# Rearranging the head of a convolution and LoRA FFN kernel: load order, place of the LoRA product, and one convolution half pulled forward

## The diff under test

Loads: group 0's left half of x, then B and A, then its right half, then W, and group 1's halves without waiting for the moves. The LoRA weights' small load goes ahead of the context weights'. TensorE transposes the context weights and spreads the LoRA weights before the tap-matrix matmuls; the fillers become three matmuls 512 columns wide. VectorE does the bias eviction before the first transposes of x, and transposes B before x's right half; GpSimd makes two copies of `toep` in ScalarE's place.

The first convolution half is put in `ps_y`. Behind it TensorE multiplies the LoRA factors into `ps_conv`; ScalarE copies that product bank by bank to SBUF (in slots of x that are loaded later) and writes group 0's bias into the same banks, on top of which the second half accumulates. ScalarE evicts that half with plain copies. W's transposes go to `ps_y`, where the LoRA product is added. Group 1's first half is convolved before the first FFN row, and its second behind row 2. Declarations of semaphores are cut from the diff.

```diff
     SPLIT_COL = WIN * CHUNKS[1][1] - PAD
-    WARM_UP = 2
+    AHEAD = 5
     LANDED = 16
...
         a_perm = sb("a_perm", [P, L])
-        wnat_t = w_nat
+        lora_t = xp[:, C - KT:C, PAD:PAD + L]
         b_nat = sb("b_nat", [P, SQ // RANK, M // SQ, RANK])
...
+        def evicted(n):
+            return QUADS * (n + 1) - (QUADS if n > 1 else 0)
+
         def conv_banks(g, b):
-            return ps_y if g == 0 and b == 1 else ps_conv
+            return ps_y if g == 0 and b == 0 else ps_conv
...
             sp.dma_start(taps[:], conv_w.rearrange("o c k -> o (c k)")).then_inc(taps_in, LANDED)
-            sp.dma_start(xp[:, 0:CG, PAD:PAD + SPLIT_COL], x[:, 0:CG, 0:SPLIT_COL]).then_inc(x_left_in[0], LANDED)
-            sp.dma_start(xp[:, 0:CG, PAD + SPLIT_COL:PAD + L], x[:, 0:CG, SPLIT_COL:L]).then_inc(x_right_in[0], LANDED)
+            def load_half(g, side):
+                cols = (slice(0, SPLIT_COL), slice(SPLIT_COL, L))[side]
+                sp.dma_start(xp[:, g * CG:(g + 1) * CG, PAD + cols.start:PAD + cols.stop], x[:, g * CG:(g + 1) * CG, cols]
+                             ).then_inc((x_left_in, x_right_in)[side][g], LANDED)
+
+            load_half(0, 0)
             for q in range(QUADS):
...
             sp.dma_start(a_nat[:], lora_a.rearrange("i r l -> (i r) l")).then_inc(a_in, LANDED)
+            load_half(0, 1)
             for t in range(MT):
                 sp.dma_start(w_nat[:, t, :], ffn_w[t * P:(t + 1) * P, :]).then_inc(w_in[t], LANDED)
+            load_half(1, 0)
             sp.dma_start(ffn_bias_rows[:], ffn_bias.rearrange("(a m) -> a m", a=1).to_broadcast([P, M])
                          ).then_inc(ffn_bias_in, LANDED)
-            sp.dma_start(xp[:, CG:2 * CG, PAD:PAD + SPLIT_COL], x[:, CG:2 * CG, 0:SPLIT_COL]
-                         ).then_inc(x_left_in[1], LANDED)
+            load_half(1, 1)
             def move(g, b, channels):
-                sp.wait_ge(conv_ready, QUADS * (HALVES * g + b + 1))
+                if g == 0 and b == 1:
+                    sp.wait_ge(conv_ready_act, QUADS)
+                else:
+                    sp.wait_ge(conv_ready, evicted(HALVES * g + b))
                 for o in channels:
                     wait_for(sp, lo_ready, nth(g - 1, o + 1))
-                    sp.dma_start(ct[b * P // 2:(b + 1) * P // 2, o, :], conv[o:P:CG, b, :, :]).then_inc(ct_in[o], LANDED)
+                    sp.dma_start(ct[b * P // 2:(b + 1) * P // 2, o, :], conv[o:P:CG, b, :, :]).then_inc(ct_in[b][o], LANDED)
...
-            AHEAD = 4
             move(0, 0, range(AHEAD))
...
                     move(0, 0, range(o + AHEAD, o + AHEAD + 1))
-            sp.dma_start(xp[:, CG:2 * CG, PAD + SPLIT_COL:PAD + L], x[:, CG:2 * CG, SPLIT_COL:L]
-                         ).then_inc(x_right_in[1], LANDED)
             for g in range(GROUPS - 1):
...
                                     ).then_inc(diag_ready, 1)
+            pool.wait_ge(toep_dve, 1)
+            for a in (2, 3):
+                repeat_toep(nc.gpsimd.tensor_copy, a).then_inc(toep_pool, 1)
+                pool.wait_ge(toep_pool, a - 1)
             for t in range(0, MT, 2):
...
             act.dma_start(cond_nat[:], cond).then_inc(cond_in, LANDED)
+            act.dma_start(lw_nat[:], lora_weights.rearrange("(i a) -> i a", a=1)).then_inc(lw_in, LANDED)
             act.dma_start(ctxw_nat[:], ctx_w).then_inc(ctxw_in, LANDED)
             act.dma_start(chan_nat[:], chan_bias.rearrange("(g o) -> g o", o=CG)).then_inc(chan_in, LANDED)
-            act.dma_start(lw_nat[:], lora_weights.rearrange("(i a) -> i a", a=1)).then_inc(lw_in, LANDED)
...
             def c_hi(g, o):
-                act.wait_ge(ct_in[o], LANDED * HALVES * (g + 1))
+                for b in range(HALVES):
+                    act.wait_ge(ct_in[b][o], LANDED * (g + 1))
                 wait_for(act, y_ps, nth(g - 1, o + 1))
...
             ).then_inc(cond_t_ready, 1)
-            act.wait_ge(toep_dve, 1)
-            for a in (2, 3):
-                repeat_toep(nc.scalar.copy, a).then_inc(toep_act, 1)
             act.wait_ge(lw_ps, 1)
-            nc.scalar.mul(lw_scaled[:], ps_conv[:, 1, 0:1], LORA_SCALE).then_inc(lw_ready, 1)
+            nc.scalar.mul(lw_scaled[:], ps_conv[:, 3, 0:1], LORA_SCALE).then_inc(lw_ready, 1)
             act.wait_ge(a_in, LANDED)
...
                           ).then_inc(a_perm_ready, 1)
+            act.wait_ge(bias_ready, 1)
+            def take_lora(a):
+                act.wait_ge(lora_ps, a + 1)
+                nc.scalar.copy(lora_t[:, a, :], ps_conv[:, a, :]).then_inc(lora_taken, 1)
+
+            def write_preset(a):
+                act.wait_ge(lora_taken, a + 1)
+                nc.scalar.copy(ps_conv[:, a, :].rearrange("p (w n) -> p w n", n=SQ),
+                               conv_bias[:, 0, a * SQ:(a + 1) * SQ].unsqueeze(1).to_broadcast([P, PER_BANK, SQ])
+                               ).then_inc(preset, 1)
+
+            take_lora(0)
+            for a in range(1, QUADS):
+                take_lora(a)
+                write_preset(a - 1)
+            write_preset(QUADS - 1)
             for t in range(1, MT, 2):
...
                     permute_l(nc.scalar.copy, w_perm[:, t, :], w_nat[:, t, :], lt).then_inc(w_perm_act, 1)
-            for lt in range(KT):
-                act.wait_ge(wnat_ps, lt + 1)
-                nc.scalar.copy(wnat_t[:, lt, :], ps_conv[:, lt, :]).then_inc(wnat_ready, 1)
+            act.wait_ge(conv_ps, HALVES)
+            for a in range(QUADS):
+                nc.scalar.copy(conv[:, 1, :, a * SQ:(a + 1) * SQ],
+                               ps_conv[:, a, :].rearrange("p (w n) -> p w n", n=SQ)).then_inc(conv_ready_act, 1)
             for lt in range(KT):
                 act.wait_ge(weff_ready, lt + 1)
-                nc.scalar.copy(wt_hi[:, lt, :], ps_conv[:, lt, :]).then_inc(wt_hi_ready, 1)
+                nc.scalar.copy(wt_hi[:, lt, :], ps_y[:, lt, :]).then_inc(wt_hi_ready, 1)
                 if lt == KT - 2:
...
             nc.vector.tensor_copy(taps_t[:], ps_y[0:CG * TAPS, 0, 0:C]).then_inc(taps_t_ready, 1)
+            dve.wait_ge(chan_in, LANDED)
+            nc.vector.tensor_copy(chan_wide[:].rearrange("g (r o) -> g r o", o=CG),
+                                  chan_nat[:].unsqueeze(1).to_broadcast([GROUPS, ROWS, CG])).then_inc(chan_wide_ready, 1)
             dve.wait_ge(toep_ps, 1)
...
             repeat_toep(nc.vector.tensor_copy, 1).then_inc(toep_dve, 1)
+            dve.wait_ge(chan_ps, 1)
+            nc.vector.tensor_copy(chan_rows[:], ps_y[:, 0, C:C + GROUPS]).then_inc(chan_rows_ready, 1)
+            dve.wait_ge(bias_ps, 1)
+            dve.wait_ge(chan_rows_ready, 1)
+            nc.vector.tensor_tensor(conv_bias[:], ps_y[:, 3, :].rearrange("p (g n) -> p g n", g=GROUPS),
+                                    chan_rows[:].unsqueeze(2).to_broadcast([P, GROUPS, N]), ALU.add
+                                    ).then_inc(bias_ready, 1)
...
                 banks = conv_banks(g, b)
-                wait_for(dve, hi_ready, nth(g, 0))
+                if g == 1 and b == 0:
+                    for o in range(CG):
+                        dve.wait_ge(ct_in[0][o], LANDED)
+                else:
+                    wait_for(dve, hi_ready, nth(g, 0))
                 dve.wait_ge(conv_ps, HALVES * g + b + 1)
...
-            dve.wait_ge(chan_in, LANDED)
-            nc.vector.tensor_copy(chan_wide[:].rearrange("g (r o) -> g r o", o=CG),
-                                  chan_nat[:].unsqueeze(1).to_broadcast([GROUPS, ROWS, CG])).then_inc(chan_wide_ready, 1)
             turn(0, 0)
             turn(0, 1)
-            dve.wait_ge(chan_ps, 1)
-            nc.vector.tensor_copy(chan_rows[:], ps_y[:, 0, C:C + GROUPS]).then_inc(chan_rows_ready, 1)
-            dve.wait_ge(bias_ps, 1)
-            dve.wait_ge(chan_rows_ready, 1)
-            nc.vector.tensor_tensor(conv_bias[:], ps_y[:, 3, :].rearrange("p (g n) -> p g n", g=GROUPS),
-                                    chan_rows[:].unsqueeze(2).to_broadcast([P, GROUPS, N]), ALU.add
-                                    ).then_inc(bias_ready, 1)
-
-            turn(0, 2)
-            turn(0, 3)
             dve.wait_ge(b_in, LANDED * QUADS)
...
                                 b_nat[:].rearrange("j i k r -> j k i r")).then_inc(bt_ready, 1)
+            turn(0, 2)
+            turn(0, 3)
             dve.wait_ge(bias_ready, 1)
             conv_evict(0, 0)
-            conv_evict(0, 1)
+            turn(1, 0)
+            turn(1, 1)
             for lt in range(KT):
-                dve.wait_ge(wnat_ready, lt + 1)
-                dve.wait_ge(lora_ps, lt + 1)
-                nc.vector.tensor_tensor(ps_conv[:, lt, :], wnat_t[:, lt, :], ps_y[:, lt, :], ALU.add
+                dve.wait_ge(lora_taken, lt + 1)
+                dve.wait_ge(wnat_ps, lt + 1)
+                nc.vector.tensor_tensor(ps_y[:, lt, :], ps_y[:, lt, :], lora_t[:, lt, :], ALU.add
                                         ).then_inc(weff_ready, 1)
```

(94 more changed lines are left out.)

## The program it belongs to

```python
# x: (128, 32, 512); conv: 32 channels in 4 groups, 9 taps, padding 4
out = lax.conv_general_dilated(x, weight, window_strides=(1,), padding=[(4, 4)],
                               dimension_numbers=('NCH', 'OIH', 'NCH'), feature_group_count=4)
c = out + einsum('nd,od->no', cond, c_weight)[:, :, None] + bias[None, :, None]
# ffn over the last axis, W: (512, 512), 8 LoRA pairs of rank 16, SCALE = 2
h = einsum('bsd,nrd->nbsr', c, lora_A)
lora_out = einsum('nbsr,nor->bso', h, lora_B * (SCALE * lora_weights)[:, None, None])
return x + einsum('bsd,od->bso', c, W) + ffn_bias + lora_out
```

## Baseline

| | |
|---|---|
| time, median of 3 runs | 139.62 us (139.34 to 140.24) |
| the profiled execution's own time, and its span | 139.49 us, 137.7 us |
| TensorE busy | 132.2 us (96%) |
| VectorE, ScalarE, GpSimd busy | 69.5, 31.4, 81.8 us |
| `ctxw_nat` landed, first convolution matmul | 5.56 us, 11.61 us |
| TensorE's second convolution half ended | 19.05 us |
| LoRA product ended | 24.40 us |
| first FFN matmul; second FFN row began | 25.52 us; 28.90 us |
| 24 tap-matrix matmuls; their eviction | 1.49 us; 0.55 us |
| channel-bias product, LoRA-weight product | 0.51 us each |
| 4 `wt_lo` evictions on VectorE; one `wt_hi` on ScalarE | 2.48 us; 0.59 us |
| one move `ct<-conv`, issue to landing | 2.5 us |
| `cond_nat` landed after its issue | 2.0 us |
| second convolution half, 96 matmuls | 3.17 us |
| granted TensorE clock, all slices | full |

### One profiled run, no edit

How to read it: one execution, slowest core, us unless ns; L and a number is a source line. 1 busy time by engine, 2 the same in 40 slices (tenths; PEclk the granted TensorE clock), 3 DMA queues, 4 the chain that set the end, 5 groups by cost and what they waited for, 6 DMA issues and landing times.

```text
span 137.7 us, 2969 instructions
## 1 busy us (share of the span) xinstructions
PE 132.2 (96%) x1243; PEld 95.6 (69%) x1243; DVE 69.5 (50%) x101; ACT 31.4 (23%) x59; POOL 81.8 (59%) x63
## 2 busy tenths in 40 slices
PE   5999999699999999999999999999999999999992
PEld 4885664387486588885674888864856888888891
DVE  3379488954882352397532822793725332223231
ACT  2523809753000007060000045300000193000000
POOL 2001930599999998779994039969970089900000
PEclk9999999999999999999999999999999999999999
DMA  4999936889999829999046575730087488033052
GB/s 55 329 317 344 368 111 152 211 201 325 288 400 243 265 74 231 335 327 396 33 102 167 193 182 142 293 151 8 21 201 231 104 205 310 23 130 152 5 199 105
DMA packets 17334, 27.30 MB, mean 198 GB/s; under 512 B 1672, under 2 KB 6440, under 8 KB 17320
## 3 DMA queue, kind: packets, MB, share of 16 engines
q1 hardware_dynamic: 15024, 22.82, 54.9%
q10 hardware_dynamic: 2296, 4.28, 9.8%
HBM read 10.31 MB, written 8.39 MB: 136 GB/s over the span
## 4 chain that ended last, share of the span: by engine, by line
PE 92%; DMA 3%; DVE 2%; issue 0%; ACTq 0%; DVEq 0%
PE ps_y L465 64%; PE ps_conv L453 18%; DMA ctxw_nat<-in_L_cond_c_weight_dram 3%; PE ps_y L532 3%; PE ps_y L453 2%; PE ps_conv L478 2%; DVE wt_lo L413 2%; PE ps_y L503 1%; PE ps_conv L525 1%; DVE ps_conv L409 1%; PE ps_y L499 0%; PE ps_conv L508 0%; DVE xp L438 0%; ACTq L277 0%; PE ps_conv L496 0%
## 5 line engine op out<-in xcount | busy, mean ns | idle before, releaser
L254 POOL TENSOR_TENSOR ct_lo<-ct,ct_hi 128x512 fp32r<-128x512 f32 x32 | 40.5, 1298 | 25.4 <-ACT ct_hi L289 25.4
L383 DVE TENSOR_TENSOR xp<-ps_y,xp 128x512 f32<-128x512 f32 x31 | 21.2, 684 | 40.6 <-PE ps_y L465 40.6
L249 POOL TENSOR_TENSOR xp<-xp,ffn_bias_rows 128x1024 f32<-128x1024 f32 x16 | 37.9, 2401 | 1.3 <-DVE xt L362 1.3
L465 PE MATMUL ps_y<-wt_hi,ct_hi 128*128 128x512 f32 (+1 forms) x132 | 35.4, 390 | 1.1 <-ACT ct_hi L289 1.1
L289 ACT CAST ct_hi<-ct 128x512 fp32r<-128x512 f32 x32 | 19.6, 621 | 70.1 <-DMA ct<-conv 69.3
L465 PE MATMUL ps_y<-wt_lo,ct_hi 128*128 128x512 f32 (+1 forms) x132 | 34.9, 385 | 0.1
L465 PE MATMUL ps_y<-wt_hi,ct_lo 128*128 128x512 f32 (+1 forms) x132 | 34.5, 383 | 0.0
L465 PEld LDWEIGHTS ps_y<-wt_hi,ct_hi 128*128 128x128 f32 x132 | 23.9, 188 | 11.5 <-issue 5.0
L465 PEld LDWEIGHTS ps_y<-wt_lo,ct_hi 128*128 128x128 f32 x132 | 24.4, 188 | 5.6 <-DVE wt_lo L413 0.7
L465 PEld LDWEIGHTS ps_y<-wt_hi,ct_lo 128*128 128x128 f32 x132 | 24.4, 188 | 4.9
L372 DVE TENSOR_TENSOR conv<-ps_conv,conv_bias 128x512 f32<-128x512 f32 x28 | 17.4, 684 | 14.8 <-PE ps_conv L453 14.8
(11 more groups left out here) (48 smaller groups left out, 37.1 us busy)
## 6 DMA issues: line engine op xcount, KB each, us to landing
ct<-conv SPq DMA_DIRECT2D x64, 128.0 KB, 2.5
out_dram<-xp SPq DMA_DIRECT2D x15, 512.0 KB, 3.4
xp<-in_x_dram ACTq DMA_DIRECT2D x2, 2048.0 KB, 12.3
xp<-in_x_dram SPq DMA_DIRECT2D x2, 1040.0 KB, 8.7
xp<-in_x_dram SPq DMA_DIRECT2D x2, 1008.0 KB, 7.1
w_nat<-in_L_ffn_W_dram SPq DMA_DIRECT2D x4, 256.0 KB, 7.0
b_nat<-in_L_ffn_lora_B_dram SPq DMA_DIRECT2D x4, 64.0 KB, 6.5
a_nat<-in_L_ffn_lora_A_dram SPq DMA_DIRECT2D x1, 256.0 KB, 6.5
```

Source lines behind the costliest of these rows:

```text
L249: nc.gpsimd.tensor_tensor(part, part, ffn_bias_rows[:].unsqueeze(1).to_broadcast([P, 2, M]), ALU.add).then_inc(xres_ready, 1)
L254: nc.gpsimd.tensor_tensor(ct_lo[:, o, :], ct[:, o, :], ct_hi[:, o, :].bitcast(F32), ALU.subtract).then_inc(lo_ready, 1)
L383: nc.vector.tensor_tensor(row, ps_y[:, n % QUADS, :], row, ALU.add).then_inc(y_ready, 1)
L465: mm = nc.tensor.matmul(ps_y[:, bank, cols], c[:, n % CG, lt * P:(lt + 1) * P], w[:, lt, cols], start=(lt == 0 and c is ct_hi and w is wt_hi),
```

## A guess before measuring

TensorE was taken as the bound, so only the head counted: the first FFN row effectively starting near 32.4 us against a break-even of 29.5 gave about 2.9 us slower, 142.5 us. Range 140.2 to 144.6 us.

## On the chip

The edit cost 2.8% of the run time.

| | before | after |
|---|---|---|
| time, median of 4 runs each | 139.90 us | 143.70 us (143.11 to 144.59) |
| ratio, with 95% interval | | 1.0275 [1.0232, 1.0317] |
| the profiled execution's own time, and its span | 139.49, 137.7 us | 144.21, 142.4 us |
| TensorE, VectorE, ScalarE, GpSimd busy | 132.2, 69.5, 31.4, 81.8 us | 133.6, 66.7, 34.1, 82.9 us |
| first convolution half starts | 11.68 us | 14.40 us |

The account below looks back on a forecast made before the run.

Parts of the forecast that it names:

- The bound and the break-even: From the second FFN row TensorE has practically no gap; the FFN may begin 3.3 us later, break-even about 29.5 us.
- The transposes of x go behind the bias eviction: Head on VectorE: x's transposes run from about 11.5 to 14.1 us, where the first convolution half then starts.
- Length of the first half: Group 0's first convolution half in the head takes 4.0 us, to 18.1 us.
- LoRA product, copies and presets: Between the halves: product takes 3.45 us, to 21.6; ScalarE's last copy and two presets hold the second half until 23.4.
- Length of the second half: Group 0's second convolution half takes 3.2 us, from 23.4 to 26.6 us.
- The rest: Before the FFN: group 1's half runs 28.8 to 32.1 us, and the first row effectively starts near 32.4.
- The other side: Head: context weights land in 2.0 us, taking some 2.6 us off, first half runs in 3.2; time about 139.1 us.

## Review

### Why the prediction was right, and which terms were off

The prediction was: 142.5 us, slower, because the head becomes longer by more than the 3.33 us of convolution that are pulled into it. Measured were 143.7 us against 139.9. The direction and the waits were right; two terms were off, the length of the second convolution half and that of the first, and they had opposite signs.

The main cause is the order of the work in front of the FFN, in two places. In the middle of the head TensorE waits 2.07 us for ScalarE to copy the LoRA product out and seed the banks again. At its start the first convolution half begins 2.7 us later, at 14.40 us; 1.7 us of this go when x alone is transposed ahead of the bias eviction. With both put back as before the change, and the rest of it kept, the kernel took 137.92 us, 1.6% less than the kernel before. Four kernels, all with the pulled half and the new order of the big loads:

| ratio to the kernel before | LoRA product between the halves, with presets | LoRA product behind the second half, without presets |
|---|---|---|
| new head (bias eviction ahead of x's transposes) | 1.0275 (the change) | 1.0205 |
| old head | 1.0141 | 0.9840 |

The old head alone wins 1.3%, the LoRA product moved back alone 0.7% (the intervals overlap), and both together 4.2%. So the two are not a plain sum: moving the product back wins 0.7% beside the new head and 3.0% beside the old one, and the old head wins 1.3% or 3.6%. Which of them is the larger these four times do not say. "LoRA product" stands here for its place, the presets and ScalarE's eviction of the second half together, and "head" for a block: the small loads, TensorE's order and fillers, the tap-matrix copies and VectorE's order. VectorE's order put back alone, with x transposed ahead of the bias eviction, gave 142.88 us and a ratio of 1.0241, which can't be told from the change's.

From the two profiles, before and after the change, the loss can be added up as later starts of the FFN: first half starts +2.7 us, and is 0.8 shorter; the LoRA product on TensorE +0.2 (3.6 against 3.45); the wait for presets +2.1; the second half 4.94 instead of 3.17, +1.8; a wait for ScalarE's eviction +0.3; and the tail of weight additions and splits that TensorE had to wait out before, 24.40 to 26.2, is covered by the pulled half, -1.8. That makes +4.5 us of the spans' +4.7. In this one execution the product's place is the larger part, 4.4 us against 1.9 for the head, but some 1.5 us of the 4.4 are a slow clock that does not come each time.

Point by point:

- *The bound and the break-even.* It was said that from the second FFN row on nothing changes, so that the pulled half gives back 3.33 us and only the head counts. This held: from row 2 of group 0 to the end the kernel before took 108.8 us and the changed one 105.6, 3.2 less. Putting the pulled half back between the FFN rows made the changed kernel 2.9% slower, 1.0575 against 1.0275 (part of that a slow clock in its first rows).
- *The transposes of x go behind the bias eviction.* Forecast was a first half that starts at 14.1 us; it started at 14.40. The term that was short is the load: 0.3 us were allowed for the small load of LoRA weights that now goes first, and the context weights landed 0.95 us later. The issue of the small load took 0.59 us on ScalarE's queue, and the transfer of the context weights 4.71 instead of 4.38.
- *Length of the first half.* 4.0 us were carried over from the kernel before; it took 3.4. The 4.0 us were misread, too: that row of the chain counts 83 of the 96 matmuls, and the half took 4.2. Nor was the old length the half's own. In the four profiles in which it starts at 14.2 to 15.0 us it took 3.4 us; in the four in which it starts at 11.6 to 12.7 (the kernel before, x's transposes alone put first, and the two with the old head) it took 4.2 to 5.1. The changed kernel, and the one with x's transposes first:

```profile
L499 PE MATMUL ps_y<-xt,toep x96: 585/588/612, 14.4 to 17.2; 32*32 32x512 f32 x96
L499 PE MATMUL ps_y<-xt,toep x96: 587/1052/1058, 12.7 to 17.3; 32*32 32x512 f32 x96
```

  A head that starts this half early therefore did not get all of it back: with x's transposes alone put first it started 1.68 us earlier and ended at the same time; its granted clock had read 0.50 since 10.0 us. Why it was low there stays open.
- *LoRA product, copies and presets.* Forecast was that the second half waits until 23.4 us; it started at 23.50. The wait was 2.07 us, in each of the profiles that keep the presets without a filler, and it was for the copy and the two presets that had been named. That the time itself came out so close is partly luck: the first half started 0.3 us late, took 0.6 less than was put in for it, and the product took 0.2 more.
- *Length of the second half.* 3.2 us were assumed, 4.94 measured: the largest miss, and the term that made the loss 4.5 us instead of 2.9. After the wait the granted clock was 0.50 from 24.0 to 27.0 us, that is, the lower of the two levels. It is not the accumulation onto seeded banks: in four other profiles with the same presets the half took 3.41 us. When the clock falls stays open. Two filler matmuls in the wait gave 1.00 behind it and a ratio of 1.0143 instead of 1.0275, but in three profiles with the same wait of 2.07 us and no filler the clock did not fall either, so it is not shown that the fillers kept it up. Nor does an execution's mean granted clock give its time: the four of the changed kernel had 0.988, 0.988, 0.976 and 1.0, and took 144.2, 144.6, 143.2 and 143.1 us. The Trainium skill, "TensorE: Matmul & The Clock Gate", Part 1, says that the throttled state is the default and activity releases it; this trace agrees in that the fall followed 2.07 us in which TensorE stood still, but the same stand in three other profiles was followed by none.
- *The rest.* The first row was expected to start, in effect, at 32.4 us; it was 34.1 (the second row's 36.83 less 2.7). The 1.7 us between are the length of the second half, 4.94 instead of 3.2.
- *The other side.* A time of 139.1 us was named, should the context weights land within 2 us of their issue and the first half run in 3.2. The half did run nearly that fast (3.4); the weights did not come early (4.71 us).

What stays open: why TensorE stood still for 1.23 us, with no semaphore wait recorded, in the second half when only the LoRA product was moved. The trace has one 16 KB packet of the instruction queue during that half, from 20.1 us on, and the DMA share was 0.07 from 21.4 to 22.0, then 0.53 to 22.6. That TensorE waited for its code is a guess from this, and a weak one: with the old head as well, such packets came between 15.0 and 15.5 and between 21.0 and 21.5 us, and the two halves ran without a stop. This stop is one reason why moving the product alone won so little.

### What to carry to other kernels

Pulling work of a later stage into a head pays only as long as the head has waits to fill; here 3.33 us of it cost 0.4 us, by one profile with and one without it. Evicting a product and seeding an accumulation in the middle of a dense stretch of TensorE puts another engine's copies into its chain: eight copies of half a microsecond cost 2.1 us of waiting, and in the changed kernel's profile 1.5 us more in clock. When one engine serves two chains, ask which of its results TensorE needs first: the bias eviction took 0.7 us but began 4.7 us after the context weights had landed, and the transposes of x stood queued behind it until 11.83 us, though in the run that puts them first they began at 8.21 us.

### What the runs showed of the hardware

- The record of the granted clock can say 1.00 while matmuls take 1.8 times as long as others of their form. In the faster kernel (old head, LoRA product behind), the first half, from 11.5 us, by its source line and by its stretch:

```profile
L478 PE MATMUL ps_y<-xt,toep x96: 587/1056/1058, 11.5 to 16.1; 32*32 32x512 f32 x96
L478 PE MATMUL ps_conv<-xt,toep x96: 587/587/611, 16.1 to 19.3; 32*32 32x512 f32 x96
```

```profile
11.60:15.90 4.30, 4.30 (x82) 1.86 (x97) 2.87 (x3) 2.46 (x9) 2.72 (x8) 1.00 1.07 373
```

  Where the record shows 0.50 (the changed kernel's second half, 24.0 to 27.0 us) matmuls of this form take up to the same 1056 ns. That the clock was low in both is the nearest reading; no run here shows it by another measure. For these heads the durations of one form said more than the clock column.
- A filler of 512 columns in the head, from 10.97 us, took 1.91 us, while the four LoRA products of the same shape took 3.6 us together behind the first half, 0.9 us each.
- ScalarE can seed PSUM for an accumulation, and the matmuls onto it run at full speed (3.41 us for 96). The Trainium skill, "PSUM — Partial Sum Buffer", The four PSUM rules, says that writes of ScalarE neither set nor clear the bit that makes a matmul accumulate; here the LoRA product's matmuls had written the same banks first. No run here tried presets on banks without that.
